# Carrying GpSimd's probability sums across both context halves, in a perceiver layer on eight cores

### Which function is being tuned?

```python
q = (scale * (layernorm(x) @ Wq + bq)).reshape(bs, q_len, 16, 64)
k = (ctx @ Wk + bk).reshape(bs, kv_len, 16, 64)
v = (ctx @ Wv + bv).reshape(bs, kv_len, 16, 64)
a = softmax(einsum('nlhd,nshd->nhls', q, k), axis=-1)
x = x + einsum('nhls,nshd->nlhd', a, v).reshape(bs, q_len, 1024) @ Wo + bo
...
x = x + self_attention(layernorm(x)) @ W_o
x = x + fp4_linear(silu(fp4_linear(x, w_gate)) * fp4_linear(x, w_up), w_down)
```

### What does the change do?

The unit of a pair's second half goes on with the `acc` of its first half, after GpSimd has multiplied `acc` and, at the fifth block, the partial output `o0` by the factor. ScalarE computes the factor as 128x4 numbers, its queue writes them to DRAM, and a second DMA reads them back spread over all partitions as `alpha_b`. `spread` and the first half's `sum_up` are gone. The sums of the last unit's last block move from TensorE to VectorE. The values of the first blocks, and several steps after the last unit (query projection, value reconstruction, keep-warm multiplications), stand at another place in the order.

```diff
     ROWS = 2 * QT
-    LAST_ALONE = 1
-    LAST_BY_DVE = (3, 5, 7, 9, 11, 13, 14)
+    LAST_BY_DVE = (3, 5, 7, 9, 11, 13, 14, 15)
...
             u, k = n // PPC - 1, n % PPC
-            if 0 <= u < UNITS and k == (0 if u == UNITS - 1 else 1):
+            if 0 <= u < UNITS and k == (0 if u == UNITS - 1 else 1) and chunk_of(u) == CHUNKS - 1:
                 tiled.append(("l", u))
-            if 0 <= u + 1 < UNITS and k == 1 and chunk_of(u + 1) == CHUNKS - 1:
-                tiled.append(("a", pair_of(u + 1)))
...
+            if n in (0, 1):
+                return range(NB * n, NB * (n + 1))
             return range(NB * (n - 1), NB * (n + 1)) if 0 <= n < N and n % 2 else ()
...
             visits += vals + tiled + whole
-        TAIL = {"x2T0": 0, "x2T1": 1, "lat": 6, "q2": 5, "kr0": 0, "kr1": 1, "vr": 6, "rT": 0, "x1": 1, "x3T": 0, "hT": 1,
+        TAIL = {"x2T0": 0, "x2T1": 1, "lat": 6, "q20": 7, "kr0": 0, "q21": 5, "kr1": 1, "vr": 6, "rT": 0, "x1": 1, "x3T": 0, "hT": 1,
                 "res": 0}
...
-        WARM = {"x": 24, "k": 1, "m": 2, "y": 2, "x2T": 9, "lat": 3, "pT0": 4, "x3T": 18, "gate": 2, "hT": 18, "res": 3}
+        WARM = {"x": 24, "k": 1, "m": 2, "y": 2, "x2T": 9, "lat": 3, "pT0": 2, "x3T": 18, "gate": 2, "hT": 18, "res": 3}
...
                 u, k = b // BPU, b % BPU
-                if k == 0 or b >= N * NB - LAST_ALONE or (u == UNITS - 1 and k in LAST_BY_DVE):
+                j, carried = pair_of(u), chunk_of(u) == CHUNKS - 1
+                if k == 0 and carried:
+                    pool.wait_ge(alpha_in, 16 * (j + 1))
+                    pool.wait_ge(acc_ok, sums_after(u - 2, BPU - 1))
+                    pool.tensor_tensor(acc[:, u % 2, :], acc[:, u % 2, :], alpha_b[:, :], ALU.mult).then_inc(acc_weighed, 1)
+                    pool.wait_ge(acc_weighed, j + 1)
+                if k == 4 and carried:
+                    pool.wait_ge(o_free, first_unit(j) + 1)
+                    for h in range(2):
+                        pool.tensor_tensor(o0[heads[h], j % 2, :], o0[heads[h], j % 2, :], alpha_b[heads[h], h * S:(h + 1) * S],
+                                           ALU.mult).then_inc(o_weighed, 1)
+                        pool.wait_ge(o_weighed, 2 * j + h + 1)
+                if k == 0 and not carried or (u == UNITS - 1 and k in LAST_BY_DVE):
                     continue
...
-                if k == 1:
-                    if u >= 2:
+                if k == 1 and not carried:
+                    if u >= 4:
...
-                else:
+                elif k:
                     pool.wait_ge(acc_ok, sums_after(u, k - 1))
-                before = prob[:, (b - 1) % PRING, :] if k == 1 else acc[:, u % 2, :]
+                before = prob[:, (b - 1) % PRING, :] if k == 1 and not carried else acc[:, u % 2, :]
                 pool.tensor_tensor(acc[:, u % 2, :], before, prob[:, b % PRING, :], ALU.add).then_inc(acc_ok, 1)
...
                 for h in range(2):
...
                 dst = begin("l", u)
-                parts = [acc[:, u % 2, :]]
-                if u == UNITS - 1:
-                    parts = [prob[:, (N * NB - k) % PRING, :] for k in range(LAST_ALONE, 0, -1)] + parts + [last_acc]
+                parts = [acc[:, u % 2, :]] + ([last_acc] if u == UNITS - 1 else [])
                 for i, part in enumerate(parts):
-                    if i == (LAST_ALONE if u == UNITS - 1 else 0):
+                    if i == 0:
                         pe.wait_ge(acc_ok, sums_after(u, BPU - 1))
-                    if i == LAST_ALONE + 1:
+                    else:
                         pe.wait_ge(last_acc_ok, len(LAST_BY_DVE) - 1)
...
-                last.then_inc(w_ps, 1)
-            def spread(j):
-                dst = begin("a", j)
-                pe.wait_ge(alpha_w_ok, j + 1)
-                for qt in range(QT):
-                    for h in range(2):
-                        last = mm(dst[heads[h], qt * P:(qt + 1) * P], alpha_w[:, j % 2, 2 * h + qt, :], ident[:, :],
-                                  start=True, stop=True)
                 last.then_inc(w_ps, 1)
...
-            dst = begin("t", "q2")
             pe.wait_ge(t_in["q"], 16)
             for d in range(KT):
+                dst = begin("t", f"q2{d}")
                 for kt in range(KT):
-                    last = mm(dst[:, d * OWN:(d + 1) * OWN], sw[:, 2, kt, tiles(d)], xn2T[:, kt, 0:OWN], start=(kt == 0),
-                              stop=(kt == KT - 1))
-            last.then_inc(w_ps, 1)
-            for d in range(KT):
+                    last = mm(dst[:, 0:OWN], sw[:, 2, kt, tiles(d)], xn2T[:, kt, 0:OWN], start=(kt == 0), stop=(kt == KT - 1))
+                last.then_inc(w_ps, 1)
                 dst = begin("t", f"kr{d}")
...
                     if d:
-                        dst = begin("t", "vr")
-                        for kt in range(KT):
-                            last = mm(dst[:, kt * D:(kt + 1) * D], latT[0:DL, tiles(kt)], wu[0:DL, 1, :], start=True,
-                                      stop=True)
-                        last.then_inc(w_ps, 1)
...
+            dst = begin("t", "vr")
+            for kt in range(KT):
+                last = mm(dst[:, kt * D:(kt + 1) * D], latT[0:DL, tiles(kt)], wu[0:DL, 1, :], start=True, stop=True)
+            last.then_inc(w_ps, 1)
             for i in range(4):
                 kt, half = i % 2, i // 2
-                if i == 0:
-                    keep_warm(WARM["pT0"])
-                    pe.wait_ge(*freed("t", "vr"))
+                if i == 2:
+                    keep_warm(WARM["pT0"], 0)
                 pe.wait_ge(t_a, a_at[f"p{4 * half + 3}"])
...
-                act.activation(alpha_w[:, j % 2, :, :], alpha[:, j % 2, :].unsqueeze(2).to_broadcast([P, 4, HD]), ACT.Exp)\
-                    .then_inc(alpha_w_ok, 1)
+                    act.wait_ge(alpha_out, 16 * (j - 1))
+                act.activation(alpha_e[:, j % 2, :], alpha[:, j % 2, :], ACT.Exp).then_inc(alpha_ok, 1)
+                act.wait_ge(alpha_ok, j + 1)
+                act.dma_start(alpha_d[j % 2, :].rearrange("(c p) -> p c", p=P), alpha_e[:, j % 2, :],
+                              allow_slow_non_contiguous=True).then_inc(alpha_out, 16)
+            def spread(j):
+                act.wait_ge(alpha_out, 16 * (j + 1))
+                if j:
+                    act.wait_ge(acc_weighed, j)
+                    act.wait_ge(o_weighed, 2 * j)
+                act.dma_start(alpha_b[:, :], alpha_d[j % 2:j % 2 + 1, :].to_broadcast([P, 2 * S])).then_inc(alpha_in, 16)
...
                     exp(b)
+                weighed = n % PPC == PPC - 1 and u + 2 < UNITS and chunk_of(u + 2)
+                if weighed:
+                    factors(pair_of(u + 2))
                 if n in query_at:
...
                     visit(*key)
-                if n % PPC == PPC - 1 and u + 2 < UNITS and chunk_of(u + 2):
-                    factors(pair_of(u + 2))
-                if n % PPC == 3 and 0 <= u < UNITS - 1 and chunk_of(u):
+                if weighed:
+                    spread(pair_of(u + 2))
+                if n % PPC == (2 if u == UNITS - 2 else 3) and 0 <= u < UNITS - 1 and chunk_of(u):
                     add_bias(pair_of(u))
...
                 at, i = slot_q(j), j % 2
-                wait(dve, alpha_w_ok, j - 1)
...
+                dve.wait_ge(negm_ok, first_unit(j) + 3)
                 dve.tensor_tensor(alpha[:, i, :], negm[:, at, 1, :].bitcast(F32), negm[:, at, 0, :].bitcast(F32), ALU.subtract)\
...
-            def weigh_chunk(j):
-                i, src = j % 2, bank_of("a", j)
-                dve.wait_ge(*filled("a", j))
-                dve.wait_ge(*freed("l", first_unit(j)))
-                dve.wait_ge(o_free, first_unit(j) + 1)
-                dve.tensor_tensor(l0[:, i, :], src[:, 0:S], l0[:, i, :], ALU.mult).then_inc(l_weighed, 1)
-                dve.tensor_tensor(o0[:, i, :], src[:, 0:S], o0[:, i, :], ALU.mult).then_inc(free_of("a", j), 1)
             def unit_sum(u):
...
                     last_added()
-                j, src = pair_of(u), bank_of("l", u)
-                l_at = l0[:, u % 2, :]
+                    return
                 dve.wait_ge(*filled("l", u))
-                if chunk_of(u) == 0:
-                    wait(dve, o_scaled, j - 1)
-                    dve.tensor_copy(l_at, src[:, 0:S]).then_inc(free_of("l", u), 1)
-                    return
-                dve.wait_ge(l_weighed, j + 1)
-                dve.tensor_tensor(l_at, src[:, 0:S], l_at, ALU.add).then_inc(free_of("l", u), 1)
-                if u == UNITS - 1:
-                    dve.wait_ge(*freed("l", u))
+                wait(dve, o_scaled, pair_of(u) - 1)
+                dve.tensor_copy(l0[:, u % 2, :], bank_of("l", u)[:, 0:S]).then_inc(free_of("l", u), 1)
...
                 at = o0[:, u % 2, :]
-                dve.wait_ge(*freed("a", pair_of(u)))
+                dve.wait_ge(o_weighed, 2 * (pair_of(u) + 1))
                 dve.wait_ge(av_ok, BPU * (u + 1))
```

(88 more changed lines are left out.)

### What does the profiler show before the change?

The page is one execution under the profiler, slowest core; times in us unless marked ns, Lnnn a source line. Parts: engine busy times, 40 slices in busy tenths (PEclk is TensorE's granted clock), DMA queues, the critical chain, the costliest instruction groups (busy, mean ns, idle before and its releaser), DMA issues.

```text
span 563.1 us, 10959 instructions; the slowest of 8 cores (561.0 to 563.1 us)
## 1 busy us (share of the span) xinstructions
PE 547.8 (97%) x4017; PEld 440.9 (78%) x4017; DVE 413.7 (73%) x533; ACT 389.0 (69%) x696; POOL 345.6 (61%) x273
## 2 busy tenths in 40 slices
PE   7889999999999999999999999999999999999987
PEld 6668778888777877888877887788887778877775
DVE  4987777988778877888678687888775746537663
ACT  5797688767667677877666777777666677674351
POOL 2757877767555688767556578776556566685000
PEclk9998999999999999999999999999999999999999
DMA  8530000200020101100020202000020430010000
GB/s 234 140 101 22 2 1 22 32 1 1 0 62 2 37 31 31 22 2 1 1 59 1 67 2 52 1 1 2 1 36 1 97 107 0 2 52 2 1 1 6
DMA packets 29956, 17.44 MB, mean 31 GB/s; under 512 B 19064, under 2 KB 27088, under 8 KB 29904
## 3 DMA queue, kind: packets, MB, share of 16 engines
q1 hardware_dynamic: 29504, 16.42, 11.8%
q10 hardware_dynamic: 400, 0.31, 0.2%
HBM read 14.50 MB, written 2.23 MB: 30 GB/s over the span
## 4 chain that ended last, share of the span: by engine, by line
PE 89%; DVE 6%; ACT 3%; issue 1%; DMA 1%; ACTq 0%; DVEq 0%
PE ps L596 34%; PE ps L729 20%; PE ps L712 11%; PE ps L713 10%; PE ps L679 7%; PE ps L745 1%; PE ps L767 1%; DMA y<-x_rows 1%; ACT prob L1071 1%; PE ps L602 1%; PE ps L755 1%; ACT ctx_hi L1124 1%; PE ps L930 1%; DVE negmp L1310 0%; ACT ks L1014 0%
## 5 line engine op out<-in xcount | busy, mean ns | idle before, releaser
L560 POOL TENSOR_TENSOR acc<-acc,prob 128x512 f32<-128x512 f32 x216 | 289.9, 1342 | 94.0 <-ACT prob L1071 67.3
L1310 DVE TENSOR_REDUCE negmp<-ps 128x2 f32<-128x1024 f32 x128 | 150.9, 1222 | 93.7 <-PE ps L679 93.5
L1014 ACT ACTIVATE ks<-ps,bT 64x512 fp32r<-64x512 f32 x128 | 87.5, 684 | 117.8 <-PE ps L596 116.1
L1071 ACT ACTIVATE prob<-ps 128x512 f32<-128x512 f32 x256 | 135.4, 602 | 6.2 <-PE ps L713 5.5
L712 PE MATMUL ps<-q,ks 128*128 128x256 f32 x512 | 129.5, 288 | 0.6 <-ACT prob L1071 0.6
L713 PE MATMUL ps<-q,k 68*128 68x256 f32 x512 | 127.4, 283 | 0.0
L729 PE MATMUL ps<-prob,v 128*64 128x256 f32 x1024 | 117.6, 382 | 0.0
L1280 DVE SCALAR_TENSOR_TENSOR ks<-ps,bT,ks 64x512 fp32r<-64x512 f32 x128 | 96.0, 750 | 9.5 <-ACT ks L1014 7.4
L712 PEld LDWEIGHTS ps<-q,ks 128*128 128x128 f32 x512 | 98.4, 192 | 3.8 <-issue 2.2
L713 PEld LDWEIGHTS ps<-q,k 68*128 68x128 f32 x512 | 98.5, 192 | 1.2
L729 PEld LDWEIGHTS ps<-prob,v 128*64 128x64 f32 x1024 | 70.7, 137 | 36.6
(11 more groups left out here) (195 smaller groups left out, 451.6 us busy)
## 6 DMA issues: line engine op xcount, KB each, us to landing
v<-ctx_T SPq DMA_DIRECT2D x6, 512.0 KB, 9.1
wq_raw<-L_xattn_Wq SPq DMA_DIRECT2D x4, 256.0 KB, 5.6
wv_raw<-L_xattn_Wv SPq DMA_DIRECT2D x4, 256.0 KB, 5.5
ff_w<-ctx_T SPq DMA_DIRECT2D x2, 512.0 KB, 12.9
wo<-L_xattn_Wo SPq DMA_DIRECT2D x8, 128.0 KB, 2.9
wk_raw<-L_xattn_Wk SPq DMA_DIRECT2D x3, 256.0 KB, 3.6
gate_rounded<-ff_w SPq DMA_DIRECT2D x22, 32.0 KB, 1.7
up_rounded<-ff_w SPq DMA_DIRECT2D x22, 32.0 KB, 1.8
```

Of the source, the lines that this page charges most:

```text
L560: pool.tensor_tensor(acc[:, u % 2, :], before, prob[:, b % PRING, :], ALU.add).then_inc(acc_ok, 1)
L1014: act.activation(ks[heads[h], g % KRING, h, :], bank_of("k", g)[heads[h], :], ACT.Identity, bias=bkT[heads[h], j:j + 1]).then_inc(khi_ok, 1)
L1071: act.activation(prob[:, b % PRING, :], bank_S(b), ACT.Exp).then_inc(exp_ok, 1)
L1310: dve.tensor_reduce(negmp[:, slot_q(pair_of(u)), :, qt, at], maxima_banks[qt], AX.X, ALU.max, negate=True)\
```

### How long did it take before?

| what | value |
| --- | --- |
| time of the profiled execution | 564.78 us |
| its span, slowest core (cores: 561.0 to 563.1) | 563.1 us |
| granted clock of the cores | 0.996 to 1.0 |
| PE busy | 547.8 us (97%) |
| DVE busy | 413.7 us (73%) |
| ACT busy | 389.0 us (69%) |
| POOL (GpSimd) busy | 345.6 us (61%) |
| chain that ended last | PE 89%, DVE 6%, ACT 3% |
| a store of 32 KB of rounded weights, issue to landing | 1.7 us |

### What happened to the run time?

Change in run time: +18.3%.

The changed kernel takes 670.81 us (670.09 to 671.56, 4 runs) against 566.0 us for the kernel before on the same chip: a ratio of 1.1834, 95% interval 1.1802 to 1.1866. The forecast was 557.4 us. The profiled execution took 670.74 us, its longest core spans 669.0 us.

The account below looks back on a forecast made before the run. TensorE was taken as the bound, so removed matrix work shortens the span almost one for one. Savings of 7.0, 0.2, 1.5 and 0.8 us make 9.5, less 0.7 for waits: 557.4 us, range 554.8 to 561.0.

Parts of the forecast that it names:

- 4 to 6 us for both: The factors' store and spreading DMA: estimated at 4 to 6 us together from a 32 KB store's 1.7 us.
- 2.97 us of idle time: ScalarE's idle time at the place where it waits for the first DMA, the factors' store: 2.97 us.
- new small waits: A deduction of 0.7 us from the predicted saving of 9.5 us.
- The rival: In each of eight pairs, late factors or a held ScalarE delay exponentials: 2.2 us a pair, 574 us; slower: chance 0.04.
- Eight sums over partitions and eight spreadings less: Removed from the chain: eight sums at 0.43 us and eight spreadings of factors at 0.44 us, saving 7.0 us.
- the first values: At the start, the first values fill part of TensorE's 1.28 us idle in 8 us, saving 0.8 us.
- its 4 us more a pair: GpSimd's additional addition and products per pair, about 4 us, which the prediction said it can carry.
- The last unit: Its sum needs eight matrix instructions instead of twelve and VectorE's old addition goes; 0.2 us counted of 0.8.
- the steps behind it: After the last unit, value reconstruction moves and the query projection is released half by half: together 1.5 us saved.

### Why was the prediction wrong?

**The main cause.** The change sends 128x4 factors to DRAM with neighbouring numbers coming from neighbouring partitions, so that one DMA makes 512 writes of four bytes into 2 KB of adjacent addresses. Such a store landed after 12 to 25 us on the slowest core and held up other transfers meanwhile. Two kernels without the second DMA, in which ScalarE waits for each store, show it: with the 512 writes set 64 bytes apart the kernel took 561.1 us and the store 2.0 us; with neighbouring addresses, 628.6 us and 10.1 us. Whether it is the shared 64 bytes or the narrow stretch of addresses (2 KB against 32 KB) that costs is open. Grouping the four factors of a partition into one run of 16 bytes brought the complete kernel from 670.8 to 566.3 us, with a store of 4.3 us on one core (medians of 2.1 to 4.7 us on the others). Without any transport it took 561.7 us: the transport is worth 109 us, more than the 105 us that were lost. Even with runs of 16 bytes the change gains nothing (566.3 us, where the kernel before took 566.4 us on the same chip), since that transport still costs 4.6 us.

**The step that failed.** The prediction said of the DMAs that they "cannot be priced from a like transfer", took the 1.7 us of a 32 KB store of rounded weights and estimated "4 to 6 us for both", with ScalarE's 2.97 us of idle time to hide its wait in. Its sum had no term for the transport beyond 0.7 us for new small waits. Measured: 12 to 25 us for the store and 5.9 us for the spreading on the slowest core, 8 to 18 us and about 17 us on core 5, and 109 us in the kernel's time. The 1.7 us belonged to a transfer with sixteen times the bytes in longer runs; nothing in it bore on single four-byte elements of adjacent addresses. The layout `"(c p) -> p c"` stood in the diff, with `allow_slow_non_contiguous=True` beside it, and was not weighed. The Trainium skill, "DMA: Bandwidth & Descriptors", section "Rules for kernel authors", says that a non-contiguous last dimension is lowered to one descriptor per element. The traces agree: the DMA queue of ScalarE has 400 packets before and 4624 with the eight stores, 528 for each, which is one for each of the 512 elements and 16 more. The Trainium skill, same page, section "Specifications", says that transfers below 512 B are done by read-modify-write. It fits that neighbours cost and separated elements do not, but no run here shows the read; and that 512 small writes are not slow as such, the store of 2.0 us shows.

**Three ways in which it reached TensorE, where the prediction had two.** ScalarE waits for the store in its order of work: its next copy stood 21.94 us for it in the first pair. GpSimd waits for the spread factors, 106.6 us in all on the slowest core, and adds no exponentials meanwhile, so that their buffers do not come free. The third was not foreseen: with the store issued and no engine waiting for it the kernel still took 611.3 us, because a load of weights issued just behind it landed after 20 us, where such loads take 2.5 to 3.7 us without the stores, and VectorE, which rounds the weights in a fixed order between row maxima, stood 13 to 15 us for each of three such loads. By steps: the store alone 50 us (561.7 to 611.3), ScalarE's wait another 17 (to 628.6), the spreading and GpSimd's wait another 42 (to 670.8). The two times in the middle are of one execution each, and the shares hold for this order of adding.

**The clock was part of the price.** TensorE is busy 564.6 us in the changed kernel and 544.4 us without the transport, with the same 3913 matrix instructions. After a hole of 17 us the granted clock stood at 0.50, that is 1.2 of 2.4 GHz, in the next 8 us. So about 20 of the 109 us are this on the slowest core, and the rest is standing still; on cores 0, 2, 5 and 7, whose second DMA was the slow one, TensorE is busy 574 to 579 us, against 539 to 542 without the transport, and the clock's part is larger.

**The rival was named, but its size was wrong.** "the factors land so late, or hold ScalarE so long, that exponentials wait" was the prediction's way to a slower kernel, at 2.2 us a pair, 574 us, with a chance of 0.04. The mechanism was the right one; without transport to measured it is 109 / 8 = 13.6 us a pair. A term that no row priced should have had a wider bound and a larger chance.

**What held.** Eight sums over partitions and eight spreadings less were to give 7.0 us, the first values 0.8 us, less 0.7 us for new small waits. With the transport left out, TensorE begins the last unit's values 6.9 us earlier than before as a mean of the eight cores (3.6 to 8.6 us; on core 2 at 506.47 instead of 514.69 us). No run separates these terms from each other. That GpSimd carries its 4 us more a pair holds too: busy 343.82 us in 460 (core 2), it leaves TensorE busy for 455.21 of them.

**What did not hold at the end.** The last unit was to give 0.2 us and the steps behind it 1.5 us. From where a core's last values begin to the end of its span it is 47.4 to 47.5 us on every core before, and 49.0 to 51.6 us without transport, 51.6 on the slowest: 1.5 to 4.1 us were lost in place of 1.7 gained. That is most of the way from the forecast of 557.4 us to the 561.7 us of the kernel without transport. Timelines of TensorE on core 2, the kernel before and then the kernel without transport:

```profile
514.69 3.67 PE L729 MATMUL ps<-prob,v 128*64 128x256 f32 x32
...
520.45 1.10 PE L782 MATMUL ps<-wo,oT 128*128 128x256 f32 x4 [0.20 <-issue]
```

```profile
506.47 3.67 PE L746 MATMUL ps<-prob,v 128*64 128x256 f32 x32
511.06 0.65 PE L760 MATMUL ps<-acc,ones 128*64 128x256 f32 x4 [0.91 <-POOL acc L577]
512.31 0.65 PE L760 MATMUL ps<-wk_raw,ones 128*64 128x256 f32 x4 [0.60 <-DVE wk_raw L1364]
...
515.76 1.10 PE L787 MATMUL ps<-wo,oT 128*128 128x256 f32 x4 [2.21 <-issue]
```

From the last values to the output projection it is 5.76 us before and 9.29 us after. First, TensorE waits for GpSimd's sum and then VectorE's. Second, by the fixed order of PSUM banks the projection `y2` takes the bank of the last sum; before, VectorE copied that sum out at once, now the bank is free only after the second reciprocal, which ends at 515.55 us:

```profile
514.60 0.95 DVE L1384 RECIPROCAL o<-ps 128x128 f32<-128x128 f32 x1
```

On core 6 of the same run the clock then falls, to 0.57 from 516 to 524 us, and the same matrix instructions take 2.04 us in place of 1.10 (a row of its windows, then one of its timeline):

```profile
516.00:524.00 8.00, 6.42 (x25) 5.73 (x26) 3.76 (x11) 1.75 (x4) 0.00 (x0) 0.57 0.00 0
517.59 2.04 PE L787 MATMUL ps<-wo,oT 128*128 128x256 f32 x4 [2.21 <-issue]
```

The clock parts the cores: cores 2, 3, 5 and 7 keep it at 1.00 in these 8 us and need 49.0 to 49.1 us from the last values to the end; cores 0, 1, 4 and 6, at 0.57 to 0.79, need 50.4 to 51.6 us. The slowest core, which sets the time, is one of these. Giving the last unit back its old division of work changed nothing (561.7 us); the wait for the bank was left in place there, and a kernel with another bank was not tried. The wait for the bank and the fall of the clock are read from the traces, not shown by a run.

### What carries over to other kernels?

Before a tiny DMA goes into a loop, write down how many runs it has and which addresses lie next to each other: 2 KB in neighbouring four-byte pieces from many partitions took 10.1 us here with no second DMA, where reading 256 KB back in rows took 4.2 to 7.2 us (medians of the cores) beside a store in 16-byte runs. If a turned layout is needed, store each partition's numbers as one run and let the reader stride, or set the pieces apart (reading such a layout back was not tried). A transfer that nobody waits for is not free either: look which other loads are issued just behind it, and who waits for those in a fixed order. And where a term has no row to price it, the range has to show that.

### What did the runs show of the hardware?

- 512 writes of four bytes per store: neighbouring addresses 10.1 us (8.2 to 21.7) to landing, 64 bytes apart 2.0 us (1.8 to 3.7). 128 writes of 16 bytes, four to each 64 bytes: 4.3 us (4.1 to 4.8) on core 5, medians of 2.1 to 4.7 us on the others. Only these distances were tried; where between 4 and 64 bytes the cost ends is open.
- Such a store delays transfers of other queues: a load of weights issued 1.5 us behind it landed after 20.04 us. A store of rounded weights took 5.0 us in place of 1.7 in the changed kernel.
- VectorE's additions of two 128x512 operands took 1.5 to 1.6 us while GpSimd was adding and 0.70 us once it had stopped, on the chain of the changed kernel; the last row, from the timeline, has GpSimd's additions, which end at 623.1 us:

```profile
620.40 1.59 DVE wk_raw L1377
622.09 1.58 DVE wk_raw L1377
623.76 0.70 DVE wk_raw L1377
615.26 7.85 POOL L576 TENSOR_TENSOR acc<-acc,prob 128x512 f32<-128x512 f32 x5
```
